# Projecting 26 of 64 head blocks in the routing phase and keeping them in SBUF

**Profile.** One profiled execution on the slowest core, in us unless ns is written; L12 is line 12 of the kernel. 1 busy time (PEld: TensorE's weight loads), 2 busy tenths in 40 slices (PEclk: granted clock), 3 DMA queues, 4 the chain that ended last, 5 costly groups with the idle time before them and its releaser, 6 DMA issues. The chain is left out here.

```text
span 2761.8 us, 55901 instructions
## 1 busy us (share of the span) xinstructions
PE 2451.8 (89%) x20840; PEld 1221.1 (44%) x20840; DVE 2178.1 (79%) x3741; ACT 1573.7 (57%) x2365; POOL 2139.1 (77%) x1248
## 2 busy tenths in 40 slices
PE   7998987999999999999999999999755299999995
PEld 3554443333333333333333333332333188888884
DVE  4557867998999899999989989991266389999980
ACT  2322225676777777677777767778634155555551
POOL 5543337999999999999999999997177566666664
PEclk9999998999999999999999999999877699999997
DMA  5785543132333233323332323200587556665554
GB/s 163 246 256 185 195 159 108 48 88 69 86 83 86 73 83 96 70 77 87 90 73 76 95 70 86 82 29 26 177 259 239 178 112 129 133 131 130 130 118 83
DMA packets 235715, 324.77 MB, mean 118 GB/s; under 512 B 31832, under 2 KB 175288, under 8 KB 234936
## 3 DMA queue, kind: packets, MB, share of 16 engines
q1 hardware_dynamic: 208088, 283.34, 35.8%
q0 software_dynamic: 27360, 37.91, 7.4%
HBM read 238.84 MB, written 145.39 MB: 139 GB/s over the span
## 5 line engine op out<-in xcount | busy, mean ns | idle before, releaser
L1093 DVE TENSOR_REDUCE p_piece_max<-p_ring 128x1 f32<-128x512 f32 (+3 forms) x2160 | 1291.6, 653 | 128.4 <-PE p_ring L177 58.8
L1156 ACT ACTIVATE p_probs<-p_st 128x1024 f32<-128x1024 f32 (+3 forms) x1280 | 1080.8, 897 | 412.0 <-PE p_st L1219 214.4
L1219 PE MATMUL p_st<-unit_q,unit_k 64*128 64x512 bf16 (+3 forms) x3520 | 432.4, 347 | 24.9 <-ACT p_probs L1156 16.8
L1237 PE MATMUL p_pv<-p_probs,unit_vg 128*32 128x512 f32 (+3 forms) x3520 | 410.0, 540 | 0.0
L1882 POOL DMA_INDIRECT out<-p_y,p_rows x142 | 223.0, 1570 | 170.5 <-ACT p_y L2001 95.4
L1023 POOL TENSOR_TENSOR p_terms<-p_head_in 128x4096 f32<-128x4096 f32 x38 | 335.8, 8837 | 4.6 <-DMA p_head_in<-head_qkv 4.5
L1050 POOL TENSOR_TENSOR p_terms<-p_head_p,p_head_in 128x4096 f32<-128x4096 f32 x38 | 335.9, 8838 | 0.0
L1054 POOL TENSOR_TENSOR p_terms<-p_terms 128x2048 f32<-128x2048 f32 (+2 forms) x114 | 299.6, 2628 | 8.9
L1027 POOL TENSOR_TENSOR p_terms<-p_terms 128x2048 f32<-128x2048 f32 (+2 forms) x114 | 299.6, 2628 | 8.9
L177 PE MATMUL p_ring<-unit_k,unit_q 64*128 64x512 bf16 (+3 forms) x1600 | 271.2, 352 | 32.8 <-DVE p_piece_max L1093 30.3
L2026 PE MATMUL p_hid_ps<-p_rT,p_w 128*128 128x256 f32 x1136 | 258.9, 381 | 5.1 <-DMA p_w<-ffn_w 4.5
(11 more groups left out here) (197 smaller groups left out, 3335.5 us busy)
## 6 DMA issues: line engine op xcount, KB each, us to landing
p_w<-ffn_w SPq DMA_DIRECT2D x142, 512.0 KB
qk_parts<-p_parts SPq DMA_DIRECT2D x64, 384.0 KB, 3.7
head_qkv<-p_heads SPq DMA_DIRECT2D x16, 1536.0 KB, 6.6
p_rows<-rows_by_expert SPq DMA_DIRECT2D x71, 258.0 KB
unit_q<-qk_parts SPq DMA_DIRECT2D x132, 128.0 KB, 3.2
unit_k<-qk_parts SPq DMA_DIRECT2D x132, 128.0 KB, 3.6
v_padded<-p_vx SPq DMA_DIRECT2D x16, 1024.0 KB, 8.2
p_head_in<-head_qkv SPq DMA_DIRECT2D x38, 384.0 KB, 3.7
```

The lines of the kernel that those rows point to most:

```text
L1093: nc.vector.tensor_reduce(piece_max[:, n % 2, h:h + heads, i, pc], ring_ps[g % RING][:, 0:heads * width].rearrange("p (h k) -> p h k", h=h ...
L1156: nc.scalar.activation(probs[:, 2 * turn_of(s, i) + u, :, 0:width], st_ps[u][:, :, 0:width], ACT.Exp).then_inc(probs_done, 1)
L1219: last = nc.tensor.matmul(st_ps[u][:, half, 0:width], k6[s][rows, PAIR * second + u, kt * P:(kt + 1) * P], q6[s][rows, PAIR * second + u, ...
L1237: last = nc.tensor.matmul(pv_ps[hh * VW:(hh + 1) * VW, skip:CT], vg[s][:, kt, hh * VW:(hh + 1) * VW], probs[:, 2 * turn_of(s, i) + hh % PA ...
```

**Timings so far.**

| What | Value |
|---|---|
| Median of 3 runs | 2763.09 us (2762.41 to 2768.35) |
| The profiled execution: its time, its span | 2763.58 us, 2761.8 us |
| Busy share of the span | PE 89%, DVE 79%, ACT 57%, POOL 77% |
| 276 to 345 us (first phase, with maxima beside it) | PE 63.10 us, DVE 56.00 us busy, clock 1.00, DMA share 0.59 |
| Weight load of a head matmul (L707, L710) | 189 and 190 ns |
| 2000 to 2120 us (routing), indirect DMAs of POOL | 78 of them, 1056 ns each |
| 2230 to 2762 us (experts) | PE 496.92 of 532 us busy, clock 0.97, DMA share 0.58 |

**Task.**

```python
xn = layernorm(x)                          # x: [4, 2048, 256]
Q = (xn @ Wq + bq).reshape(B, S, 16, 16)   # likewise K, V
score = einsum('bsid,bsjd->bsij', Q, K) / 4      # among the 16 heads of one token
attn = einsum('bsij,bsjd->bsid', softmax(score), V)
h = xn + mla(rmsnorm(xn, g1))              # causal attention, latent k and v
t = rmsnorm(h, g2)
logits = t @ gate_w                        # 8 experts, top 2
moe = sum over the two chosen experts of gate * (silu(t @ w1[e]) @ w2[e])
out = x + attn + h + moe
```

**Patch.** In chunks 0 to 12 the third and fourth block are no longer projected in the first phase: only their 8 gate columns are computed, taken and kept. The scaled weights and biases are stored to HBM. The routing loads them, transposes the normalised rows `xn` of these blocks, projects them and keeps the 26 blocks in SBUF, where the experts phase reads them. To make room, some tiles of the routing share memory with others.

```diff
+LATE_CHUNKS = (T // P - P2_BLOCKS) // 2     # 13
+def has_late(n):
+    return not isinstance(n, int) or n < LATE_CHUNKS
...
 # first phase, SyncE
-                sp.dma_start(head_qkv[b, c], heads[:, s, :, 0:3 * D]).then_inc(heads_stored[s], 16)
+                rows = slice(0, 2 if has_late(n) else TT)
+                sp.dma_start(head_qkv[b, c][:, rows, :], heads[:, s, rows, 0:3 * D]).then_inc(heads_stored[s], 16)
...
+                        wait_apart(sp, w_scaled, 1, apart)
+                        sp.dma_start(head_w, wh[:, :, 0:3 * D]).then_inc(head_w_stored, 16)
+                        sp.dma_start(head_b, bh[:, 0:3 * D]).then_inc(head_w_stored, 16)
...
 # first phase, VectorE
+                cols = slice(3 * D if t >= 2 and has_late(n) else 0, 3 * D + E)
+                nc.vector.scalar_tensor_tensor(heads[:, s, t, cols], heads_ps[:, cols], rms[:, s, t:t + 1], bh[:, cols],
...
 # first phase, TensorE
+                if t >= 2 and has_late(n):
+                    for k in range(KD):
+                        last = nc.tensor.matmul(heads_ps[:, 3 * D:3 * D + E], hT[:, s, k, t * P:(t + 1) * P], wh[:, k, 3 * D:],
+                                                start=k == 0, stop=k == KD - 1)
+                    last.then_inc(heads_done, 1)
+                    return
...
 # routing, SyncE
+            sp.dma_start(wh[:, :, :], head_w).then_inc(late_loaded, 16)
+            sp.dma_start(bh[:, :], head_b).then_inc(late_loaded, 16)
...
 # routing, VectorE
+            def take_late(n, j):
+                if j == 0:
+                    dve.wait_ge(late_loaded, 32)
+                dve.wait_ge(late_done, 2 * n + j + 1)
+                nc.vector.tensor_tensor(late[:, 2 * n + j, :, :].rearrange("p i d -> p (i d)"), late_ps[:, 0:3 * D], bh[:, :],
+                                        ALU.add).then_inc(late_taken, 1)
...
                 nc.vector.tensor_tensor(either[:, TT:2 * TT, :], chosen[:, :, 0, :], chosen[:, :, 1, :], ALU.add
                                         ).then_inc(either_done, 1)
+                if n and has_late(n - 1):
+                    take_late(n - 1, 1)
                 dve.wait_ge(ediff_done, n + 1)
...
                     add_x(*after(b, c + 2), n + 2)
+                if has_late(n):
+                    take_late(n, 0)
...
 # routing, ScalarE
+                if has_late(n):
+                    act.wait_ge(xT_done, n + 1)
+                    act.wait_ge(late_done, 2 * n)
+                    nc.scalar.copy(xT[:, :, :].rearrange("p k t -> p (k t)"), xT_ps[:, :]).then_inc(xT_copied, 1)
                 if ahead >= 2:
                     make_xn(*after(b, c + 2), n + 2)
...
 # routing, TensorE
+            def transpose_late(c, n):
+                pe.wait_ge(xn_made, n + 1)
+                pe.wait_ge(xT_copied, n)
+                for k in range(KD):
+                    for j in range(2):
+                        last = nc.tensor.transpose(xT_ps[:, (2 * k + j) * P:(2 * k + j + 1) * P],
+                                                   xn[:, c % 2, 2 + j, k * P:(k + 1) * P], ident[:, :])
+                last.then_inc(xT_done, 1)
+
+            def project_late(n, j):
+                if j == 0:
+                    pe.wait_ge(late_loaded, 32)
+                    pe.wait_ge(xT_copied, n + 1)
+                pe.wait_ge(late_taken, 2 * n + j)
+                for cols in (slice(0, 2 * D), slice(2 * D, 3 * D)):
+                    for k in range(KD):
+                        last = nc.tensor.matmul(late_ps[:, cols], xT[:, k, j * P:(j + 1) * P], wh[:, k, cols],
+                                                start=k == 0, stop=k == KD - 1)
+                last.then_inc(late_done, 1)
+
             def body(b, c, n, ahead):
+                if has_late(n):
+                    transpose_late(c, n)
                 if ahead >= 2:
                     project(*after(b, c + 2), n + 2, 0)
                 ranks(n)
                 if ahead >= 2:
                     project(*after(b, c + 2), n + 2, 1)
+                if has_late(n):
+                    for j in range(2):
+                        project_late(n, j)
...
 # experts, SyncE, VectorE, GpSimd and ScalarE
-                if n == 0:
-                    for m in range(QB):
-                        load_block(m)
-                if n in LOADED:
-                    load_block(LOADED[n])
...
-                k = qkv[:, m % QB, 1, :].rearrange("p (j d) -> p j d", d=DH)
+                k = late[:, m, 1, :].rearrange("p (j d) -> p j d", d=DH)
```

More of the change, by code:

```diff
@@ L214, in phase1_project @@
         SHARED["routing"] = (gate_o, gate_x)
+        head_w = nc.dram_tensor("head_weights", [P, KD, 3 * D], F32, kind="Internal").ap()
+        head_b = nc.dram_tensor("head_bias", [P, 3 * D], F32, kind="Internal").ap()
+        SHARED["head_w"] = (head_w, head_b)
         row_stats = SHARED["row_stats"] = keep("row_stats", [P, 2, B * NC * TT])
@@ L257, in phase1_project @@
         gate_steps = sem("p1_gate_steps")
+        head_w_stored = sem("p1_head_w_stored")
         wo_loaded = sem("p1_wo_loaded")
@@ L407, in _ @@
                 wait_apart(sp, heads_stored[s], 16 * B * NC // 2, apart)
+            wait_apart(sp, head_w_stored, 32, apart)
             wait_apart(sp, unit_loaded, N_LOAD, apart)
@@ L541, in take_heads @@
                     dve.wait_ge(gate_taken, n + 1)
-                nc.vector.scalar_tensor_tensor(heads[:, s, t, :], heads_ps[:, 0:3 * D + E], rms[:, s, t:t + 1], bh[:, :],
+                cols = slice(3 * D if t >= 2 and has_late(n) else 0, 3 * D + E)
+                nc.vector.scalar_tensor_tensor(heads[:, s, t, cols], heads_ps[:, cols], rms[:, s, t:t + 1], bh[:, cols],
                                                ALU.mult, ALU.add).then_inc(heads_taken, 1)
@@ L1284, in route @@
     gate_o, gate_x = SHARED["routing"]
+    ident = SHARED["consts"][0]
     attn_rows = SHARED["attn_rows"]
@@ L1291, in route @@
         nc.sbuf_tensor("tiles_of_experts", [P, 2, N_TILE], mybir.dt.int32, side="right"))
+    late = SHARED["late"] = SHARED["stack"].enter_context(
+        nc.sbuf_tensor("late_heads", [P, 2 * LATE_CHUNKS, 3, D], F32, side="right"))
+    head_w, head_b = SHARED["head_w"]
     with ExitStack() as ctx:
@@ L1296, in route @@
         bank = lambda name: ctx.enter_context(nc.psum_tensor(name, [P, CT], F32))
+        wh = sb("p3_wh", [P, KD, 3 * D])
+        bh = sb("p3_bh", [P, 3 * D])
+        xT = sb("p3_xT", [P, KD, 2 * P])
         before = sb("p3_before", [P, P], BF16)
@@ L1302, in route @@
         half = sb("p3_minus_half", [P, TT])
-        blank = sb("p3_blank", [P, ROW_TILE // P, RW])
+        blank = sb("p3_blank", [P, RW])
         g2 = sb("p3_g2", [P, D])
@@ L1343, in route @@
         jump = sb("p3_jump", [P, E])
-        past = sb("p3_past", [P, N_TILE, E])
-        past_j = sb("p3_past_j", [P, N_TILE, E])
-        table_f = sb("p3_table_f", [P, 2, N_TILE])
+        past = raw[:, 0:N_TILE * E].rearrange("p (n e) -> p n e", e=E)
+        past_j = spread[:, 0:N_TILE * E].rearrange("p (n e) -> p n e", e=E)
+        table_f = raw[:, N_TILE * E:N_TILE * (E + 2)].rearrange("p (i n) -> p i n", i=2)
         mla_ps = [ctx.enter_context(nc.psum_tensor(f"p3_mla{i}_ps", [P, 2, CT], F32)) for i in range(2)]
         small_ps = bank("p3_small_ps")
+        xT_ps = bank("p3_xT_ps")
+        late_ps = ctx.enter_context(nc.psum_tensor("p3_late_ps", [P, 2 * CT], F32))
         rank_ps = small_ps[:, 0:(TT + 1) * E].rearrange("p (t e) -> p t e", e=E)
@@ L1356, in route @@
         last_quotient = sem("p3_last_quotient")
+        late_loaded = sem("p3_late_loaded")
+        xT_done = sem("p3_xT_done")
+        xT_copied = sem("p3_xT_copied")
+        late_done = sem("p3_late_done")
+        late_taken = sem("p3_late_taken")
         gate_copied = sem("p3_gate_copied")
@@ L1433, in store_blank @@
                 sp.dma_start(sorted_rows[E * CAP + i * ROW_TILE:E * CAP + (i + 1) * ROW_TILE, :]
-                             .rearrange("(r p) d -> p r d", p=P), blank[:, :, :]).then_inc(tail_stored, 16)
+                             .rearrange("(r p) d -> p r d", p=P),
+                             blank[:, :].unsqueeze(1).to_broadcast([P, ROW_TILE // P, RW])).then_inc(tail_stored, 16)
             def quotients_of_last(n):
@@ L1467, in _ @@
                 sp.dma_start(sorted_rows[bass.ds(row, ROW_TILE), :].rearrange("(r p) d -> p r d", p=P),
-                             blank[:, :, :]).then_inc(tail_stored, 16)
+                             blank[:, :].unsqueeze(1).to_broadcast([P, ROW_TILE // P, RW])).then_inc(tail_stored, 16)
             wait_apart(sp, tail_stored, 16 * (2 * E - 1), apart)
@@ L1475, in _ @@
         def _(pool):
-            nc.gpsimd.memset(blank[:, :, 0:D + 1], 0.0)
+            nc.gpsimd.memset(blank[:, 0:D + 1], 0.0)
             nc.gpsimd.memset(ones[:, :], 1.0)
@@ L1486, in _ @@
             nc.gpsimd.iota(token[:, :], [[P, B * NC * TT]], base=0, channel_multiplier=1).then_inc(consts, 1)
```

(17 more changed lines are left out.)

**Effect.** Run time stayed within half a per cent, down by 0.33%.

The changed kernel took 2755.23 us (median of 8 runs, 2752.27 to 2761.06), the kernel before in the same comparison 2765.02 us (2762.41 to 2768.35). The ratio is 0.9967, with a 95% interval of 0.9957 to 0.9977: faster by 0.33%, about 9 us. The profiled execution took 2753.13 us with a span of 2751.3 us, 10.5 us under that of before.

The account below looks back on a forecast made before the run. TensorE was taken to bound the first phase and GpSimd the routing. First phase -50, routing +31, experts -3 and weights +3 us sum to -19 us: 2744 us, range 2718 to 2772.

Parts of the forecast that it names:

- The step that failed: First phase, 13 chunks: moving the wide matmuls of 26 blocks out saves 3.8 us a chunk, -50 us.
- The price of a block: First phase, TensorE: a block costs 2.98 us, its gate columns still about 0.7 us, so 2.3 us is freed.
- The discount for busy DMA engines and a busy VectorE: First phase: of 4.6 us freed a chunk only 3.8 us counted, with DMA engines 0.74 busy and VectorE 56 of 69 us.
- The routing: Routing, 13 chunks: the moved projections come back and lengthen each chunk by 2.4 us, +31 us.
- the chain: Routing, from one first eviction to the next: 13.7 us a chunk at the fast rate, 1.7 us more than before.
- The part up to the ranks: Routing, from the first eviction's end: second projection, transposes, half the next projection and ranks take 3.0 + 0.7 + 2.0 + 0.4 us.
- The low clock: Routing, TensorE: part of the chunks run slow, so 2.4 us a chunk was taken instead of 1.7 us.
- The rival: Routing: TensorE stays low throughout, 6.1 us become 10.6 us in 13 chunks, another 50 us, near 2795 us; slower overall 0.17.
- The small terms: Experts: 26 loads that hid behind matmuls go, -3 us; storing and loading the weights, +3 us.

**Why the prediction came out as it did.**

The prediction was 2744 us, -19 us, with -50 us in the first phase, +31 us in the routing, -3 us in the experts and +3 us for the weights. The kernel took 2755.23 us, ratio 0.9967 [0.9957, 0.9977], about -9 us. It was right in direction and its range held the time, but it was twice too large. The main cause of the measured outcome is a trade of nearly equal parts: the first phase, bound by TensorE, got 39.5 us shorter, and the routing took 29.4 us back. With all late work left out of the routing (late work is the projection of the 26 moved blocks and what belongs to it) the kernel took 2724.11 us, so that work costs 31 us.

**The step that failed: 3.8 us a chunk over 13 chunks of the first phase, -50 us.** It measured -39.5 us, which is 3.0 us a chunk; in seven more kernels with the same first phase it was -35 to -40 us. The price of a block, forecast at 2.3 us freed, came out right, but by two errors that cancel: a full block takes 2.61 to 2.71 us of TensorE from one start to the next and not 2.98, one of gate columns alone 0.36 to 0.46 us and not 0.7, so 2.25 us goes. The discount for busy DMA engines and a busy VectorE was right in size for most chunks and missed the others. The first eight chunks gave 3.4 to 3.7 us each (20.5 to 20.9 us became 16.8 to 17.3); of their 4.5 us, 0.5 us turned into a wait of TensorE for the scaled rows of the next chunk, which the kernel before does not have. In the five later ones:

| Chunk | Before, us | After, us | What shows in its stretch |
|---|---|---|---|
| ninth | 33.2 | 33.8 | TensorE waits 7.4 us for the last loads of the first attention unit (3.8 before); ScalarE waits 13.7 us for a store of parts; granted clock 0.90 (0.95 before) |
| tenth | 28.2 | 24.5 | |
| eleventh | 28.3 | 25.8 | granted clock 0.93 (1.00 before) |
| twelfth | 29.2 | 27.9 | granted clock 0.88 (1.00 before) |
| thirteenth | 27.7 | 24.2 | |

The prediction cut all chunks evenly, and the loss sat in three of them: the ninth, where a longer wait for transfers took what TensorE gave up, and two where TensorE, with less to do, ran at its low clock for part of the time. Those three miss about 8 us against 3.7 us each. That the clock is the cause in the eleventh and twelfth shows when traces of the same work are compared. The twelfth chunk took 25.5 us where the clock stayed at 1.00, 26.3 and 26.7 us at 0.94, and 27.8 to 28.2 us at 0.88; the eleventh 24.6 us at 1.00, 25.8 at 0.93 and 26.7 to 27.2 at 0.87. The twelfth before, after, and in a kernel with another routing but the same first phase:

```profile
280.10:309.20 29.10, 25.84 (x99) 12.02 (x98) 23.59 (x49) 6.77 (x18) 10.59 (x14) 1.00 0.52 175
```
```profile
245.20:273.10 27.90, 24.28 (x92) 11.62 (x91) 21.70 (x48) 6.86 (x17) 10.64 (x14) 0.88 0.48 151
```
```profile
252.30:277.90 25.60, 21.63 (x92) 10.23 (x91) 21.09 (x43) 6.89 (x18) 10.54 (x14) 1.00 0.44 135
```

In the ninth chunk, with the two value halves of that unit loaded first of its 26 loads and not last, the wait fell only to 5.4 us and the time of the kernel stayed at 2755.37 us, so which load is last was not the point; that the DMA engines set the ninth chunk is argued from these waits, not shown by a run.

**The routing: +31 us forecast, 29.4 us measured, and the main mechanism as described.** It was said that the second late block of a chunk is projected after the first one's eviction and ahead of the ranks (the small matmuls that number the tokens of each expert), on which VectorE waits. The trace shows it: ranks ready to run at 2052.64 us, run at 2058.15 us. With the second block behind the ranks, all work kept, the kernel took 2744.91 us, 10 us less. The split inside the term was wrong, and that its errors cancelled was luck. At full rate the chain was forecast at 13.7 us a chunk; in a kernel with five added matmuls that keep TensorE busy, and with GpSimd's inverse root (the operation behind each chunk's eight indirect DMAs) moved behind the fifth, it was 12.5 us, at a granted clock of 1.00. The part up to the ranks, forecast at 6.1 us, was 5.2 us there. The low clock was forecast at 0.7 us a chunk, since only part of the chunks was to be slow, and takes 1.7 us in most late chunks and 2.6 us in every fourth: the second projection takes 4.5 or 5.5 us instead of 2.85, and 12.5 + 1.7 us is the length of 14.2 us that most chunks have. The Trainium skill ("TensorE: Matmul & The Clock Gate", section "What's actually happening") says that a gate passes either half or all of the clock's pulses, by how busy the engine was; the trace agrees, with 0.50 behind an idle time of 2.85 us and 1.00 a few microseconds later.

**Taking away the low clock alone did not bring it back.** With five matmuls a chunk added in TensorE's idle time the clock was 1.00 from 2040 to 2120 us and the kernel took 2748.02 us, 7 us less, at 13.87 us a chunk. With GpSimd's inverse root behind the fifth of eight indirect DMAs as well it took 2731.25 us; the order with the second block behind the ranks and the same move took 2729.55 us; the move alone 2749.33 us. So in the best of these kernels the late work costs 5 to 7 us over the 2724.11 us without it, and some 24 us of the 31 are order and pace; whether the kernel without late work would gain by that move too was not tested. The second limit shows as ranks that VectorE takes up 1.4 us after TensorE's recorded end. It is not the overlap with GpSimd's operation: with that behind the seventh DMA, where it ends before the ranks do, the delay was the same 1.4 us and the time 2748.37 us. The delay arises on TensorE, between the second late projection, whose eviction is on time, and the ranks: in 17 of the 22 chunks with the delay in this kernel and in the one with the added matmuls alone, ScalarE reads the transposes between them 0.9 us or more after their start, against 0.64 us in the kernel of 2731.25 us. Why the earlier place removes it is open.

The Trainium skill ("TensorE: Matmul & The Clock Gate", section "Seeing it yourself") warns that the clock's events in a profile have been unreliable. An unrecorded low clock would make ranks late as these are. One thing speaks for it: in the two kernels with added matmuls and this delay, 22 of 26 ranks have a projection at the full rate ahead of them and come 1.4 to 1.8 us late, while the four whose projection is recorded at the low clock come with no delay (0.03 to 0.05 us). But four of these times to the transposes' reading were 1.6 to 1.8 us, where half the clock would make at most 1.3 us of 0.64, one early chunk of the changed kernel has both a recorded low clock and the delay, and no run here shows that it was an unrecorded low clock.

**The rival** was a TensorE at its low level through the whole routing, near 2795 us. It did not come: the granted clock rose from 0.79 to 0.85 over 80 us of the routing, as TensorE went from 41.00 to 65.75 us busy there. The low level came in nearly every late chunk, but mainly for the second projection.

**The small terms.** The experts were to gain 3 us from 26 loads less. Their own stretch got no shorter (0.4 us longer; between 1.2 us shorter and 0.5 us longer in the eight other kernels), so this term was nothing. The 2.6 us at the passage into it are of this one trace: the passage took 30.6 us before and 28.0 us after, but 29.4 to 30.9 us in the eight others, which have the same experts phase. Storing and loading the weights was to cost 3 us; the second phase and the start of the routing together took 1.8 us more.

**What to carry to other kernels.**

Work moved out of a phase that one engine fills is worth its full length there only in chunks where nothing else is close behind and the granted clock stays up; read each chunk's own waits, above all one that waits for a batch of loads, before multiplying. Where moved work lands in a phase with idle time on its engine, ask what stands behind it in that engine's order: here 31 us were paid, of which reordering one projection and one small GpSimd operation gave back about 26 us (2755.23 us against 2729.55 us). A chain across engines can have several limits a microsecond apart, so a remedy that is right may show a third of its worth until the next one is met: 10 us, 7 us and 4 to 6 us alone, 24 and 26 us in pairs.

**What the runs showed of the hardware.**

- An fp32 projection of 8 instructions (four of 512 columns, four of 256) took 2.74 us at the full clock and 4.2 to 5.5 us where the granted clock had fallen. In the changed kernel an idle time of 2.85 us came before these falls. In the kernel with added matmuls a fall is recorded behind 2.11, 2.26 and 3.35 us of idle time and none behind 2.07 to 2.09 us, but there the ranks came late.
- The same work of the first phase's twelfth chunk took 25.5 us at a granted clock of 1.00, 26.7 us at 0.94 and 27.9 us at 0.88.
- The start that a waiting engine shows can be later than the recorded end of the matmul it waits for: by 0.03 to 0.05 us in nine chunks in a row of the changed kernel, by 1.38 to 1.76 us in most chunks of two kernels whose recorded clock was 1.00 there, and by up to 2.70 us with the second block behind the ranks. Ends of matmuls are modelled; the waiting engine's start is the safer mark.
- Four fp32 matmul instructions with 8 columns each still take 0.36 to 0.46 us of TensorE from one start to the next.
